# Mixture of experts: gate weights applied to the experts' outputs instead of to their inputs

**Profile.** How to read it: one execution, slowest core, us unless ns; L and a number is a source line. 1 busy time by engine, 2 the same in 40 slices (tenths; PEclk the granted TensorE clock), 3 DMA queues, 4 the chain that set the end, 5 groups by cost and what they waited for, 6 DMA issues and landing times.

```text
span 405.0 us, 10887 instructions
## 1 busy us (share of the span) xinstructions
PE 377.2 (93%) x3697; PEld 296.0 (73%) x3699; DVE 241.0 (60%) x1045; ACT 179.7 (44%) x565; POOL 145.6 (36%) x347
## 2 busy tenths in 40 slices
PE   5899989989998998999999999989999999999796
PEld 2544656666564698999999978867777788777695
DVE  3567878877888542223235537875457666666444
ACT  2336756666674732323251632102245545544453
POOL 1367877787778510000020051040023333333210
PEclk9999999999999999999999999999999999999999
DMA  6600000000294114344434400000000000000002
GB/s 205 248 17 6 11 15 9 10 9 15 56 287 145 42 41 121 127 144 157 145 106 142 152 6 2 0 2 2 0 2 2 1 2 2 2 2 0 2 26 80
DMA packets 19031, 23.69 MB, mean 59 GB/s; under 512 B 3074, under 2 KB 10914, under 8 KB 18978
## 3 DMA queue, kind: packets, MB, share of 16 engines
q1 hardware_dynamic: 17826, 21.83, 17.2%
q10 hardware_dynamic: 1152, 1.18, 0.9%
HBM read 21.96 MB, written 1.05 MB: 57 GB/s over the span
## 4 chain that ended last, share of the span: by engine, by line
PE 63%; issue 15%; DVE 9%; POOL 7%; ACT 3%; DMA 1%; POOLq 0%; SPq 0%; DVEq 0%; ACTq 0%
PE ps L568 15%; PE ps L448 7%; PE ps L465 7%; PE ps L575 7%; PE ps L637 6%; DVE nsh L928 5%; POOL rs L1259 4%; PE ps L1321 3%; POOL qk L1252 2%; PE ps L555 2%; PE ps L547 2%; PE ps L622 2%; PE ps L459 1%; DVE nmh L928 1%; DMA kt<-in_kt 1%
## 5 line engine op out<-in xcount | busy, mean ns | idle before, releaser
L928 DVE CUSTOM_DVE_ANT_0 nsh<-causal,ps 128x128 f32<-128x128 f32 x256 | 55.9, 283 | 13.6 <-PE ps L448 12.4
L981 DVE TENSOR_TENSOR hid<-gel,ps 128x512 f32<-128x512 f32 x32 | 22.0, 688 | 58.5 <-ACT gel L823 57.2
L823 ACT ACTIVATE gel<-ps 128x512 f32<-128x512 f32 x32 | 19.1, 597 | 62.7 <-PE ps L568 62.7
L765 ACT ACTIVATE pth<-ps 128x512 f32<-128x512 f32 x64 | 34.6, 596 | 20.4 <-PE ps L453 20.4
L383 POOL TENSOR_SCALAR_AFFINE_SELECT pth<-pth 128x512 f32<-128x512 f32 x64 | 39.2, 637 | 9.8 <-ACT pth L765 9.8
L448 PE MATMUL ps<-kbd,qkr 32*128 32x512 f32 x128 | 36.1, 639 | 2.6 <-DVE nmh L928 1.4
L1252 POOL TENSOR_TENSOR qk<-rtm 128x256 f32<-128x256 f32 x16 | 11.6, 725 | 66.4 <-DVE rtm L1522 66.4
L568 PE MATMUL ps<-xx,ewi 128*128 128x128 f32 x256 | 31.9, 278 | 1.8 <-issue 1.7
L568 PE MATMUL ps<-xx,swi 128*128 128x128 f32 x256 | 31.7, 277 | 1.5 <-DVE hid L981 1.5
L637 PE MATMUL ps<-we,sc 128*128 128x128 f32 x256 | 32.8, 281 | 0.0
L568 PEld LDWEIGHTS ps<-xx,ewi 128*128 128x128 f32 x256 | 29.8, 192 | 3.7 <-issue 3.7
(11 more groups left out here) (187 smaller groups left out, 863.2 us busy)
## 6 DMA issues: line engine op xcount, KB each, us to landing
ewi<-in_ewi SPq DMA_DIRECT2D x32, 256.0 KB, 2.9
ewo<-in_ewo SPq DMA_DIRECT2D x16, 256.0 KB, 3.5
mk<-in_masks SPq DMA_DIRECT2D x16, 64.5 KB, 1.9
vs<-in_v SPq DMA_DIRECT2D x16, 64.0 KB, 1.8
out_dram<-fin SPq DMA_DIRECT2D x8, 128.0 KB, 1.8
xx<-in_xt SPq DMA_DIRECT2D x1, 768.0 KB, 4.4
kt<-in_kt SPq DMA_DIRECT2D x1, 768.0 KB, 6.1
wsub<-in_wsub SPq DMA_DIRECT2D x1, 516.0 KB, 4.5
```

Of the source, the lines that this page charges most:

```text
L765: act.activation(pth[:, m % 2, HQ * g:HQ * (g + 1), :], turned_bank(m, g).rearrange("p (j q) -> p j q", j=HQ), ACT.Exp, scale=-1.0).then_i ...
L928: ins = dve.tensor_tensor_reduce(nsh[:, g % 2, j, :], causal[:, :], bank[3 + g % 2][:, j * P:(j + 1) * P], 1.0, -3 * NEG, ALU.add, ALU.min ...
L981: dve.tensor_tensor(hid[:, t % 2, w, :], gel[:, w, :], room[2 * w + 1], ALU.mult).then_inc(b_hid[w], 1)
```

**Starting point.**

| | before |
|---|---|
| median of 3 runs | 406.69 us (406.49 to 407.72) |
| profiled execution, its own time | 406.77 us |
| span in the profile | 405.0 us |
| TensorE busy (PE) | 377.2 us, 93% |
| VectorE busy (DVE) | 241.0 us, 60% |
| ScalarE busy (ACT) | 179.7 us, 44% |
| GpSimd busy (POOL) | 145.6 us, 36% |
| chain that ended last | PE 63%, issue 15%, DVE 9%, POOL 7%, ACT 3% |

**Computes.**

```python
gate = jax.nn.softmax(x @ Wg + bg, axis=-1)
topk_vals, topk_idx = jax.lax.top_k(gate, TOP_K)
onehot = jax.nn.one_hot(topk_idx, NUM_EXPERTS, dtype=gate.dtype)
gate_sparse = jnp.einsum('bsk,bske->bse', topk_vals, onehot)
gate_sparse = gate_sparse / jnp.sum(gate_sparse, axis=-1, keepdims=True)
y = jnp.einsum('bsi,eoi->bseo', x, We) + be[None, None, :, :].transpose(0, 1, 2, 3)
out = jnp.einsum('bseo,bse->bso', y, gate_sparse)
```

**Change tried.** The experts' outputs are now computed from the unscaled `c2t`, as tokens x (expert, feature), in three pieces: experts 0 to 2, 3 to 6, and 7. Under each piece lies a bf16 product of a tile of ones with a tile that has the bias in three bf16 parts in three rows. The outputs are then scaled by `gs`, one scalar per token, while they are read from PSUM: VectorE takes experts 0 to 2 and adds them to the residual, ScalarE scales experts 7 and 3 to 6 into SBUF, GpSimd sums those five, and VectorE adds the two sums. In the last tile VectorE alone sums all eight. The splitting, turning and spreading of the weights is gone. The groups are now of ten and six tiles, the bias is loaded as a 128 x 1,024 array and cut into parts by GpSimd during the gated block, and the order of the pieces around the end of the mixture and GpSimd's first weight selections in the second layer is moved.

```diff
-    GROUPS = ((0, 8), (8, B))
+    GROUPS = ((0, 10), (10, B))
...
+        def five(t):
+            pool.wait_ge(c_s, t + 1)
+            pool.tensor_tensor(par[:, t % 2, :, :], scl[:, t % 2, 0:2, :], scl[:, t % 2, 2:4, :], ALU.add).then_inc(c_par, 1)
+            pool.wait_ge(c_par, 2 * t + 1)
+            pool.tensor_tensor(par[:, t % 2, 0, :], par[:, t % 2, 0, :], par[:, t % 2, 1, :], ALU.add).then_inc(c_par, 1)
+            pool.wait_ge(c_par, 2 * t + 2)
+            ge(pool, c_xs, t - 1)
+            pool.tensor_tensor(fivesum[:, t % 2, :], par[:, t % 2, 0, :], scl[:, t % 2, 4, :], ALU.add).then_inc(c_sum, 1)
...
-        def spread_weights(t):
...
-            for j in range(2):
-                ins = pe.matmul(spread(t)[j], ones[r, :], gbd[r, t // 4, 4 * j:4 * j + 4, :], start=True, stop=True)
-            ins.then_inc(c_gb, 1)
-
-        def experts(t):
...
-            for q in range(PARTS):
-                pe.matmul(to, gst[r, t // 4, :], bep[r, q, :], start=(q == 0), stop=False)
...
-                ins = pe.matmul(to, sc[:, t % 2, e, :], load["we"][:, e * P:(e + 1) * P], start=False, stop=(e == NE - 1))
-            ins.then_inc(c_y, 1)
+        def outputs_of(to, t, lo, hi):
+            c = slice(lo * P, hi * P)
+            pe.matmul(to, onesb[:, :], bias_parts[:, c], start=True, stop=False)
+            return pe.matmul(to, c2t[:, t, :], load["we"][:, c], start=False, stop=True)
+
+        def experts_first(t):
+            ge(pe, c_a, t - 1)
+            pe.wait_ge(b_c, t + 1)
+            outputs_of(first_experts(t)[:, 0:OWN * P], t, 0, OWN).then_inc(c_za, 1)
+
+        def experts_last(t):
+            ge(pe, c_s7, t)
+            ge(pe, c_xt, t - 3)
+            outputs_of(last_expert, t, NE - 1, NE).then_inc(c_z7, 1)
+
+        def experts_next(t):
+            ge(pe, c_s, t - 1)
+            outputs_of(next_experts(t), t, OWN, NE - 1).then_inc(c_zb, 1)
 
         def turn(t):
-            ge(pe, c_xs, t + 1)
-            ge(pe, c_xt, t - 1)
-            pe.transpose(room[t % 2][:, P:2 * P], xx[:, 0, t, :], ident[:, :]).then_inc(c_xp, 1)
+            pe.wait_ge(c_xs, t + 1 if t < B - 2 else B)
+            ge(pe, c_xt, t)
+            pe.wait_ge(c_s7, min(t + 4, B))
+            pe.transpose(turned_x, xx[:, 0, t, :], ident[:, :]).then_inc(c_xp, 1)
...
         for t in range(B):
...
+            if t + 1 < B:
+                experts_first(t + 1)
+                if t == 0:
+                    gate_logits(1)
+                experts_last(t + 1)
+                experts_next(t + 1)
+            if t == 5:
+                logits(1)
+            if t >= 2:
+                turn(t - 2)
...
+        def scaled_last(t):
+            act.wait_ge(c_z7, t + 1)
+            act.wait_ge(c_g, t // SPLIT + 1)
+            ge(act, c_sum, t - 1)
+            act.activation(scl[:, t % 2, 4, :], last_expert, ACT.Copy, scale=gs[:, t, NE - 1:NE]).then_inc(c_s7, 1)
+
+        def scaled_next(t):
+            act.wait_ge(c_zb, t + 1)
+            for e in range(OWN, NE - 1):
+                ins = act.activation(scl[:, t % 2, e - OWN, :], next_experts(t)[:, (e - OWN) * P:(e - OWN + 1) * P], ACT.Copy,
+                                     scale=gs[:, t, e:e + 1])
+            ins.then_inc(c_s, 1)
...
         for t in range(B):
+            if t < B - 1:
+                scaled_last(t)
+            if t >= 3:
+                turned_input(t - 3)
+            if t < B - 1:
+                scaled_next(t)
...
-        def scaled(t):
-            dve.wait_ge(c_gb, t + 1)
-            ge(dve, c_y, t - 1)
-            for j in range(2):
-                dve.tensor_tensor(sc[:, t % 2, 4 * j:4 * j + 4, :], c2t[:, t:t + 1, :].to_broadcast([P, 4, P]),
-                                  spread(t)[j].rearrange("p (e s) -> p e s", e=4), ALU.mult).then_inc(c_sc, 1)
+        def summed(t):
+            a, z = acc[:, t % 2, :], first_experts(t)
...
+            dve.scalar_tensor_tensor(a, z[:, 0:P], gs[:, t, 0:1], xx[:, 0, t, :], ALU.mult, ALU.add).then_inc(c_acc, 1)
+            dve.wait_ge(c_acc, 2 * t + 1)
+            dve.scalar_tensor_tensor(a, z[:, P:2 * P], gs[:, t, 1:2], a, ALU.mult, ALU.add).then_inc(c_acc, 1)
+            dve.wait_ge(c_acc, 2 * t + 2)
+            dve.scalar_tensor_tensor(a, z[:, 2 * P:3 * P], gs[:, t, 2:3], a, ALU.mult, ALU.add).then_inc(c_a, 1)
...
+        def mixed(t):
+            dve.wait_ge(c_sum, t + 1)
+            dve.wait_ge(c_a, t + 1)
+            dve.tensor_tensor(xx[:, 0, t, :], acc[:, t % 2, :], fivesum[:, t % 2, :], ALU.add).then_inc(c_xs, 1)
...
-        load.add("mixture", "be", [P, P])
-        load.add("mixture", "own8", [P, NE])
+        load.add("mixture", "be", [P, NE * P])
```

More of the change, by code:

```diff
@@ L195, in layer0 @@
     wg = sb("wgt", [P, 2, B])
-    bep = sb("bep", [P, PARTS, P], BF16)
-    res1 = sb("res1", [P, P])
-    ones = sb("ones", [P, P], BF16)
+    onesb = sb("onesb", [P, P], BF16)
     L = sb("L", [P, B, NE])
@@ L209, in layer0 @@
     gs = sb("gs", [P, B, NE])
-    gsp = sb("gsp", [P, B, 4, NE], BF16)
     space = on.scratch()
@@ L257, in layer0 @@
     g2 = sb("g2s", [P, B, NE])
[L258 to L261, removed]
+    bias_hi = sb("bias_hi", [P, NE * P], BF16)
+    bias_mid = sb("bias_mid", [P, NE * P], BF16)
+    bias_rest = sb("bias_rest", [P, NE * P])
+    bias_parts = sb("bias_parts", [P, NE * P], BF16)
+    acc = sb("acc", [P, 2, P])
+    scl = sb("scl", [P, 2, 5, P])
+    par = sb("par", [P, 2, 2, P])
+    fivesum = sb("fivesum", [P, 2, P])
     s_idx, s_ident, s_emb, s_wqk, s_wvo, s_rope0, s_own, s_causal = (sem(n) for n in (
@@ L283, in layer0 @@
     b_dn = [sem("b_dn_e"), sem("b_dn_s")]
-    b_est, b_g, b_relu, b_l, b_lc, b_m, b_d, b_e, b_s, b_r, b_w, b_sh, b_sh1, b_c, b_logits, b_bias, b_res, b_ones = (sem(n) for n in (
+    b_est, b_g, b_relu, b_l, b_lc, b_m, b_d, b_e, b_s, b_r, b_w, b_sh, b_sh1, b_c, b_logits, b_bias, b_res = (sem(n) for n in (
         "b_est", "b_g", "b_relu", "b_l", "b_lc", "b_m", "b_d", "b_e", "b_s", "b_r", "b_w", "b_sh", "b_sh1", "b_c", "b_logits",
-        "b_bias", "b_res", "b_ones"))
+        "b_bias", "b_res"))
     c_t, c_L, c_r, c_e, c_w, c_g = (sem(n) for n in ("c_t", "c_L", "c_r", "c_e", "c_w", "c_g"))
-    c_part, c_tp, c_gt, c_bd, c_bd2, c_gb, c_sc, c_y, c_xs, c_xp, c_xt = (sem(n) for n in (
-        "c_part", "c_tp", "c_gt", "c_bd", "c_bd2", "c_gb", "c_sc", "c_y", "c_xs", "c_xp", "c_xt"))
+    c_za, c_z7, c_zb, c_a, c_acc, c_s7, c_s, c_par, c_sum, c_xs, c_xp, c_xt = (sem(n) for n in (
+        "c_za", "c_z7", "c_zb", "c_a", "c_acc", "c_s7", "c_s", "c_par", "c_sum", "c_xs", "c_xp", "c_xt"))
     on.c_xt = c_xt
@@ L302, in small, with first_experts, next_experts @@
         return room[6 - 2 * g], room[7 - 2 * g]
-    def spread(t):
-        return (room[6], room[7]) if t % 2 == 0 else (room[2], room[3])
+    OWN = 3
+    def first_experts(t):
+        return room[0] if t % 2 == 0 else room[2]
+    def next_experts(t):
+        return room[7] if t % 2 == 0 else room[3]
+    last_expert, turned_x = room[1][:, 0:P], room[1][:, P:2 * P]
     block = on.block
@@ L412, in _ @@
                 apart_queries(t)
-        pool.memset(ones[:, :], 1.0).then_inc(b_ones, 1)
-        pool.memset(gsp[:, :, :, :], 0.0).then_inc(b_ones, 1)
         load.wait(pool, "mixture")
@@ L421, in scale_shared @@
                 pool.tensor_scalar(est[:, 1, b, :], est[:, 1, b, :], wg[:, 1, b:b + 1], 1.0, ALU.mult, ALU.mult).then_inc(b_sh, 1)
[L423 to L428, removed]
+        def five(t):
[6 more added lines that the diff above has]
+            pool.tensor_tensor(fivesum[:, t % 2, :], par[:, t % 2, 0, :], scl[:, t % 2, 4, :], ALU.add).then_inc(c_sum, 1)
+        pool.wait_ge(a_x, B)
+        hi, mid, low = (slice(32 * i, 32 * i + 1) for i in range(3))
+        pool.memset(onesb[:, :], 1.0).then_inc(b_bias, 1)
+        pool.memset(bias_parts[:, :], 0.0).then_inc(b_res, 1)
+        pool.tensor_copy(bias_hi[:, :], be[:, :]).then_inc(b_res, 1)
+        pool.wait_ge(b_res, 2)
+        pool.tensor_copy(bias_parts[hi, :], be[hi, :]).then_inc(b_bias, 1)
+        pool.tensor_tensor(bias_rest[:, :], be[:, :], bias_hi[:, :], ALU.subtract).then_inc(b_res, 1)
+        pool.wait_ge(b_res, 3)
+        pool.tensor_copy(bias_parts[mid, :], bias_rest[mid, :]).then_inc(b_bias, 1)
+        pool.tensor_copy(bias_mid[low, :], bias_rest[low, :]).then_inc(b_res, 1)
+        pool.wait_ge(b_res, 4)
+        pool.tensor_tensor(bias_parts[low, :], bias_rest[low, :], bias_mid[low, :], ALU.subtract).then_inc(b_bias, 1)
+        pool.wait_ge(b_bias, 4)
         scale_shared(0)
-        apart_by_expert(0)
-        apart_by_expert(1)
+        five(0)
         scale_shared(1)
-        apart_by_expert(3)
+        for t in range(1, B - 1):
+            five(t)
     @block.tensor
@@ L595, in gate_logits, with logits @@
             ins.then_inc(b_l, 1)
-        def logits(g, half):
-            lo = GROUPS[g][0]
-            for b in range(lo + 4 * half, lo + 4 * half + 4):
```

(182 more changed lines are left out.)

15 lines of the change are left out of this document (removed).

**Predicted.** TensorE was taken to pace the mixture stage at 2.88 us a tile. Terms of -2.2 us (tiles), -2.0 us (stalls) and +1.2 us (given back) sum to -3.0 us: 403.7 us predicted, range 400.0 to 407.6 us.

**Effect.** Change in run time: -0.89%.

The changed kernel takes 403.42 us (median), the kernel before 406.36 us in the same comparison: ratio 0.9911, 95% interval 0.9891 to 0.9931, faster by 2.9 us. The ratios are taken without slow executions, here one of the changed kernel at 406.44 us with a granted clock of 0.942; the medians alone stand at 0.993, inside the interval. The prediction of 403.7 us held in its total. A second comparison gave 401.52 against 406.69 us, ratio 0.9869 (0.9836 to 0.9901).

The account below looks back on a forecast made before the run.

Parts of the forecast that it names:

- The term per tile: Mixture stage, TensorE: 0.78 us of products replaced by 0.55 to 0.65 us, about 0.15 us a tile, 2.2 us over 15 tiles.
- The removed stalls: Mixture stage: splitting, turning and spreading the second group's weights lengthened two intervals; without it about 2.0 us are gained.
- work the prediction had put at nothing: GpSimd's parts of the bias and sums of five were to fall into long idle stretches; nothing counted.
- the last tile's chain of sums: End of the mixture: VectorE's sums, together with the later routing of a first group of ten, cost perhaps 0.5 us.
- The rival: Mixture stage: ScalarE becomes the pace at about 3.2 us a tile, adding 4.8 us, ending near 410 us; slower 0.19.

**Why the total was right and its parts were not.**

**The main cause.** The kernel got faster because TensorE needs less time for the mixture: from its first mixture product to the second layer's first product the profile shows 52.7 us before and 46.8 us after, -5.9 us, of which 0.44 us are routing products moved ahead of the stage. One profile each of the kernel before and of two variants of it, with the row of routing products cut or lengthened, agree within 0.05 us, and so do four profiles of the changed kernel and of variants of its routing products; that part hardly varies from execution to execution. With 0.44 us of extra bias products put on TensorE for each tile, the interval from tile to tile rose from 2.32 to 2.76 us and the kernel took 406.6 us, 5.1 us above the same variant without them, level with the kernel before (ratio 0.9989, 0.9958 to 1.0021). So TensorE paces the stage after the change; before it, the trace shows no idle time of TensorE in a steady tile.

**The term per tile was mis-sized.** The prediction took 0.15 us off a tile of 2.88 us; the steady tile is 0.56 us shorter. It had the expert products unchanged, since they stream the same 1,024 columns; in three wide pieces they take 1.78 us where eight took 1.89 us. It had 0.55 to 0.65 us for the bias products; they take 0.43 us where 0.78 us were removed. And the turn takes 0.11 us instead of 0.2 us: in both kernels 0.20 us pass from the start of a turn to that of a product on 32 rows or 32 columns (before, 279.06 to 279.26; after, 265.45 to 265.65) and 0.11 us to one on 128 x 128 (before, 284.89 to 285.00; after, 276.78 to 276.89), and in a steady tile what follows the turn now is of the second kind.

**The removed stalls were right.** Two intervals of 3.91 and 3.82 us, where the second group's weights were split, turned and spread, are gone: about 2.0 us.

**What took the gain back inside the stage was seen only in part.** 15 x 0.56, 2.0 and the 0.44 us of moved routing would be some 10.8 us. The pooling products of the late tiles cost under 0.1 us a tile before, as they or the products beside them ran on 32 rows at the same time or, in the last interval, stood where no spread product was left, and 0.44 us or more a tile now (five intervals, some 2.9 us over the steady one when a wait is left out). TensorE waits 1.07 us once, through GpSimd, whose work the prediction had put at nothing: it scales three tiles of the gated block ahead of its sums for the next tile, and ScalarE's scaling waits for those sums. It waits 0.57 us once for VectorE. At the end it waits 0.36 and 0.30 us around the last turns, the cost by the last tile's chain of sums that the prediction had. That leaves 5.7 us, near the 5.9 us measured.

**The rival did not come true.** The prediction feared ScalarE as the pace at 3.2 us a tile, and had 0.39 us for each of five scalings. Four of them in a row took 1.13 us. The timeline of ScalarE for one round (turned tile L862, four scalings L856, the fifth L851):

```profile
255.17 0.28 ACT L862 ACTIVATE xx<-ps 128x128 f32<-128x128 f32 x1 [0.48 <-PE ps L652]
255.35 1.13 ACT L856 ACTIVATE scl<-ps,gs 128x128 f32<-128x128 f32 x4
256.34 0.39 ACT L851 ACTIVATE scl<-ps,gs 128x128 f32<-128x128 f32 x1
257.50 0.28 ACT L862 ACTIVATE xx<-ps 128x128 f32<-128x128 f32 x1 [0.76 <-PE ps L652]
```

It waits 0.76 us in every steady round for TensorE's turn, so its own work is some 1.6 us of the 2.32.

**Why the total still came out.** By luck: two errors cancelled. The stage gained 5.9 us where the sum had 3.0, and the profile of the changed kernel loses 3.7 us elsewhere, none of which the prediction took off: 1.25 us in the start and 1.7 us behind the first group's routing products, both at half the granted clock; 0.44 us in the gated block for the four routing records moved there; and in the second layer one wait of 0.38 us for VectorE, which all five profiles of the changed kernel and its variants have and none of the three of the kernel before and its variants. The loss in the start does not need the change: with eight routing records added behind 218 us, the kernel before met the same fall at the same place. Over the executions with a clock on record (for the kernel before, those of the later comparisons), the clock tells the same: where its mean is 0.997 or more the changed kernel's median is 400.5 us and that of the kernel before 405.7 us (-5.2 us); where it is 0.995 or less, 403.7 and 408.0 us (-4.3 us). The low clock was met in 14 of 25 executions of the changed kernel and in 12 of 40 of the kernel before; in the one comparison that has both, in 3 of 6 and in 5 of 17. At equal clock the change is worth 4 to 5 us; at the median it is 2.9 us in the first comparison and 5.2 us in the second.

**What stays open** is whether the change makes the low clock more frequent. Both profiles of the changed kernel show a fall right behind its row of ten narrow products (20 records). With the row cut in two or three no profile has it there, but the times (401.5 and 402.4 us) are not below the 401.5 us that the unaltered changed kernel took beside the variant with three rows; and 24 such records in a row in the kernel before brought no fall behind them in its profile and cost 1.1 us, of which 0.9 us are the products themselves, while its mean clock was low in 7 of 11 executions. The fall is shown; that the row is its cause is neither shown nor excluded.

**What to carry to other kernels.**

Where TensorE is the pace, size a rewrite by start-to-start times of products of the new shape, not by counting columns: the same fp32 columns in wide pieces were cheaper by 6%, and taking the scaling of inputs off TensorE (the spread products) was worth more than the bias products that replaced it. Before adding up a gain per tile, ask what small work ran beside the products that go away; here it came to light once they were gone. And compare executions at the same granted clock, since here the median at a low and at a full clock lay 2.3 to 3.2 us apart, as much as the change moved the first comparison.

**What the runs showed of the hardware.**

VectorE's operations with two operands in SBUF were held up while GpSimd added tiles in SBUF, and those with one operand in PSUM were not. Timeline rows of VectorE and then of GpSimd in the changed kernel:

```profile
254.24 0.80 DVE L1118 TENSOR_TENSOR xx<-acc,fivesum 128x128 f32<-128x128 f32 x1 [1.89 <-POOL fivesum L436]
255.17 0.35 DVE L1093 SCALAR_TENSOR_TENSOR acc<-ps,gs,xx 128x128 f32<-128x128 f32 x1
...
256.21 0.28 DVE L1118 TENSOR_TENSOR xx<-acc,fivesum 128x128 f32<-128x128 f32 x1
```

```profile
254.17 0.72 POOL L431 TENSOR_TENSOR par<-scl 128x256 f32<-128x256 f32 x1
254.97 0.45 POOL L433 TENSOR_TENSOR par<-par 128x128 f32<-128x128 f32 x1
255.50 0.46 POOL L436 TENSOR_TENSOR fivesum<-par,scl 128x128 f32<-128x128 f32 x1
256.56 0.78 POOL L431 TENSOR_TENSOR par<-scl 128x256 f32<-128x256 f32 x1 [0.60 <-ACT scl L856]
```

The same addition of VectorE (L1118) takes 0.80 us when it starts just behind a GpSimd addition, ending as that has ended, and 0.28 us when GpSimd is idle; the operation with a PSUM operand (L1093) takes its 0.35 us beside a running GpSimd addition. The Trainium skill, "SBUF — State Buffer", section "SBUF: two separate sides", says that VectorE's operations with two SBUF inputs and GpSimd's operations that read SBUF share a pair of ports, which one of them holds for a whole instruction; the trace agrees (0.80 against 0.28 us). The prediction had counted nothing for GpSimd's sums; where VectorE ended TensorE's wait of 0.57 us, one of its small additions ahead had taken 0.75 us instead of 0.2 us in this way.

The granted clock fell from its upper to its lower level, 1.00 to 0.50, while TensorE's records were dense (from 235.0 to 238.4 us in the changed kernel, behind 2.3 us of products of 8 columns); it also fell in places that have no such products, as from 9.7 to 13.1 us in the same execution.
